# Stage between two large products: shorter chains for the norms, one batch for five token tiles, and another order on three engines

### Which function is being tuned?

```python
def layer(x, mask, weight, bias, W_up, gate_w, expert_bias, lora_A, lora_B):   # x: 8192 tokens x 4096
    bm = mask.reshape(128, 32, 128, 32).sum(axis=(1, 3)) > 0           # 32x32 blocks
    w = (weight.reshape(128, 32, 128, 32) * bm[:, None, :, None]).reshape(4096, 4096)
    x = x + layernorm(layernorm(x) @ w.T + bias)                       # first product
    h = layernorm(x)
    one_hot = eye(4)[argmax(h @ gate_w.T + expert_bias, axis=-1)]
    z = einsum('nh,erh->ner', h, lora_A)
    delta = einsum('neh,ne->nh', einsum('ner,ehr->neh', z, lora_B), one_hot)
    return x + layernorm(h @ W_up.T + delta)                           # second product
# layernorm(x) = (x - mean) / sqrt(var + 1e-5), no scale, no shift
```

### What was edited?

The three later norms form their variance from sums without dividing first (multiply, then one fused multiply and subtract; the square root takes the scale), which is one reduction in place of two operations, and no separate mean; the third norm is applied as subtract and multiply, so it needs no product of mean and reciprocal. The second norm runs for tiles 0, 1, 2 singly and for 3 to 7 as one batch, and its shift is formed for all tiles at the end. Each norm is split into a head and a reciprocal, with other work possibly between them. `FIRST`, the positions of transposes, gates and squares, and the lists of VectorE and ScalarE are reordered. The first loads of x for the residual wait for the mask chunk of their own slot rather than for the last one.

```diff
@@ -26,7 +26,8 @@
 NCH = JN * KC // CK
 RING = 12
 
-FIRST = [(j, i) for i in range(6) for j in range(3)] + [(0, 6), (1, 6), (0, 7), (2, 6), (1, 7), (2, 7)]
+FIRST = [(0, 0), (1, 0), (0, 1), (1, 1), (2, 0), (2, 1)] + [(j, i) for i in range(2, 5) for j in range(3)] + \
+    [(0, 5), (1, 5), (0, 6), (2, 5), (1, 6), (0, 7), (2, 6), (1, 7), (2, 7)]
 LAST = [(13, 0), (14, 0), (13, 1), (14, 1), (15, 0), (15, 1)] + [(j, i) for i in range(2, 8) for j in (13, 14, 15)]
 ATTN = [(j, i) for j in range(JN) for i in range(TC)]
 FFN = FIRST + [(j, i) for j in range(3, 13) for i in range(TC)] + LAST
@@ -36,7 +37,11 @@
 TILE_END = [max(POS[3 if t < JN else 5, t % JN, i] for i in range(TC)) + 1 for t in range(2 * JN)]
 TILE_HEAD = [min(POS[3 if t < JN else 5, t % JN, i] for i in range(TC)) for t in range(2 * JN)]
 ROW_END = [max(POS[5, j, i] for j in range(JN)) for i in range(TC)]
-F0 = [8, 11, 14, 17, 20, 23, 26, 28]
+TR_A = [5, 7, 10, 13, 16, 19, 21, 24]
+TR_B = [6, 8, 11, 14, 17, 20, 22, 25]
+SQ_A = [0, 0, 0, 9, 12, 15, 18, 21]
+SQ_B = [0, 0, 0, 10, 13, 16, 19, 22]
+GATE = [7, 9, 12, 15, 18, 21, 23, 26]
 
 
...
+        acc_v = acc[:, :].rearrange("p (s i j) -> p s i j", s=2, j=16)
+        SUM, SQ, VAR, SD, R, C = range(6)
+        s2 = lambda f, i, n: st2[:, f * 8 + i:f * 8 + i + n]
+        s3 = lambda f, i: st3[:, i * 6 + f:i * 6 + f + 1]
+        s4 = lambda f, i: st4[:, i * 7 + f:i * 7 + f + 1]
+        LN2_SET = [(0, 1), (1, 1), (2, 1), (3, 5)]
...
@@ -184,7 +190,7 @@
                 for h in range(2):
                     s = (i % 2) * 2 + h
                     if i < 2:
-                        e.wait_ge(v_seg, NCH)
+                        e.wait_ge(v_seg, NCH - 3 + s)
                     else:
                         e.wait_ge(v_n3, 2 * (i - 2) + h + 1)
                         e.wait_ge(a_sq3, 2 * (i - 2) + h + 1)
@@ -379,16 +385,17 @@
                     mid_tensor(e, r, 8 + n, transposes, gates)
 
         def mid_tensor(e, r, p, transposes, gates):
-            if p == F0[r] - 2:
+            if p == TR_A[r]:
+                e.wait_ge(v_n3, 2 * r + 1)
+                transposes(TC + r, mo[:, r * 4096:(r + 1) * 4096], (0, 1))
+            if p == TR_B[r]:
+                e.wait_ge(v_n3, 2 * r + 2)
+                transposes(TC + r, mo[:, r * 4096:(r + 1) * 4096], (2, 3))
+            if p == GATE[r]:
                 if r == 0:
                     e.wait_ge(d_ag, 16)
                     e.wait_ge(v_bm, NCH)
                 gates(r)
-            if p == F0[r] - 4:
-                e.wait_ge(v_n3, 2 * r + 2)
-                transposes(TC + r, mo[:, r * 4096:(r + 1) * 4096], (0, 1))
-            if p == F0[r] - 3:
-                transposes(TC + r, mo[:, r * 4096:(r + 1) * 4096], (2, 3))
 
...
-            def stat_head(sm, base, s, a_sum, a_sq):
-                e.wait_ge(sm, base + 2)
-                e.tensor_scalar(s[:, 0:1], a_sum, 1.0 / D, None, ALU.mult).then_inc(sm, 1)
-                e.wait_ge(sm, base + 3)
-                e.tensor_mul(s[:, 3:4], s[:, 0:1], s[:, 0:1]).then_inc(sm, 1)
-                e.wait_ge(sm, base + 4)
-                e.scalar_tensor_tensor(s[:, 3:4], in0=a_sq, scalar=1.0 / D, in1=s[:, 3:4],
-                                       op0=ALU.mult, op1=ALU.subtract).then_inc(sm, 1)
-
-            def stat_tail(sm, base, s, rq, i):
-                e.reciprocal(rq[:, 2 * i:2 * i + 1], s[:, 4:5]).then_inc(sm, 1)
-                e.wait_ge(sm, base + 6)
-                e.scalar_tensor_tensor(rq[:, 2 * i + 1:2 * i + 2], in0=s[:, 0:1], scalar=-1.0,
-                                       in1=rq[:, 2 * i:2 * i + 1], op0=ALU.mult, op1=ALU.mult).then_inc(sm, 1)
-
-            def ln2(i):
-                s = st2[:, (i % 2) * 5:(i % 2 + 1) * 5]
-                e.wait_ge(v_ev, POS[3, JN - 1, i] + 1)
-                e.wait_ge(a_q, POS[3, JN - 1, i] + 1)
-                if i >= 2:
-                    e.wait_ge(v_s2, 7 * (i - 1))
-                e.reduce_sum(s[:, 1:2], acc_s[:, i * 16:(i + 1) * 16], axis=AX.X).then_inc(v_s2, 1)
-                e.reduce_sum(s[:, 2:3], acc_q[:, i * 16:(i + 1) * 16], axis=AX.X).then_inc(v_s2, 1)
-                stat_head(v_s2, 7 * i, s, s[:, 1:2], s[:, 2:3])
-                e.wait_ge(a_sd2, i + 1)
-                stat_tail(v_s2, 7 * i, s, rq2, i)
+            def ln2(g):
+                i, n = LN2_SET[g]
+                e.wait_ge(v_ev, POS[3, JN - 1, i + n - 1] + 1)
+                e.wait_ge(a_q, POS[3, JN - 1, i + n - 1] + 1)
+                e.reduce_sum(st2[:, 0:16].rearrange("p (f i) -> p f i", i=8)[:, :, i:i + n],
+                             acc_v[:, :, i:i + n, :], axis=AX.X).then_inc(v_s2, 1)
+                e.wait_ge(v_s2, 4 * g + 1)
+                e.tensor_mul(s2(VAR, i, n), s2(SUM, i, n), s2(SUM, i, n)).then_inc(v_s2, 1)
+                e.wait_ge(v_s2, 4 * g + 2)
+                e.scalar_tensor_tensor(s2(VAR, i, n), in0=s2(SQ, i, n), scalar=float(D), in1=s2(VAR, i, n),
+                                       op0=ALU.mult, op1=ALU.subtract).then_inc(v_s2, 1)
+
+            def ln2_r(g):
+                i, n = LN2_SET[g]
+                e.wait_ge(a_sd2, g + 1)
+                e.reciprocal(s2(R, i, n), s2(SD, i, n)).then_inc(v_s2, 1)
 
             def residual(i, h):
                 n = (i % 2) * 2 + h
                 e.wait_ge(d_xr[n], 16 * (i // 2 + 1))
-                e.wait_ge(v_s2, 7 * i + 7)
-                if i >= 2:
-                    e.wait_ge(v_s3, 7 * (i - 1))
-                e.scalar_tensor_tensor(out=xhalf(i, h), in0=mohalf(i, h), scalar=rq2[:, 2 * i:2 * i + 1],
+                e.wait_ge(v_s2, 4 * min(i, 3) + 4)
+                e.scalar_tensor_tensor(out=xhalf(i, h), in0=mohalf(i, h), scalar=s2(R, i, 1),
                                        in1=xhalf(i, h), op0=ALU.mult, op1=ALU.add,
-                                       accum_out=sums_h[:, n:n + 1]).then_inc(v_res, 1)
+                                       accum_out=hs3[:, 4 * i + h:4 * i + h + 1]).then_inc(v_res, 1)
 
             def ln3(i):
-                s = st3[:, (i % 2) * 5:(i % 2 + 1) * 5]
-                n = (i % 2) * 2
                 e.wait_ge(v_res, 2 * i + 2)
                 e.wait_ge(a_sq3, 2 * i + 2)
-                e.tensor_add(s[:, 1:2], sums_h[:, n:n + 1], sums_h[:, n + 1:n + 2]).then_inc(v_s3, 1)
-                e.tensor_add(s[:, 2:3], ss_h[:, n:n + 1], ss_h[:, n + 1:n + 2]).then_inc(v_s3, 1)
-                stat_head(v_s3, 7 * i, s, s[:, 1:2], s[:, 2:3])
+                e.reduce_sum(st3[:, i * 6:i * 6 + 2], hs3[:, 4 * i:4 * i + 4].rearrange("p (f h) -> p f h", h=2),
+                             axis=AX.X).then_inc(v_s3, 1)
+                e.wait_ge(v_s3, 5 * i + 1)
+                e.tensor_mul(s3(VAR, i), s3(SUM, i), s3(SUM, i)).then_inc(v_s3, 1)
+                e.wait_ge(v_s3, 5 * i + 2)
+                e.scalar_tensor_tensor(s3(VAR, i), in0=s3(SQ, i), scalar=float(D), in1=s3(VAR, i),
+                                       op0=ALU.mult, op1=ALU.subtract).then_inc(v_s3, 1)
+                e.tensor_scalar(s3(C, i), s3(SUM, i), 1.0 / D, None, ALU.mult).then_inc(v_s3, 1)
+
+            def ln3_r(i):
                 e.wait_ge(a_sd3, i + 1)
-                stat_tail(v_s3, 7 * i, s, rq3, i)
+                e.reciprocal(s3(R, i), s3(SD, i)).then_inc(v_s3, 1)
 
             def apply3(i):
-                e.wait_ge(v_s3, 7 * i + 7)
+                e.wait_ge(v_s3, 5 * i + 5)
                 for h in range(2):
-                    e.tensor_scalar(out=mohalf(i, h), in0=xhalf(i, h), scalar1=rq3[:, 2 * i:2 * i + 1],
-                                    scalar2=rq3[:, 2 * i + 1:2 * i + 2], op0=ALU.mult,
-                                    op1=ALU.add).then_inc(v_n3, 1)
+                    e.tensor_scalar(out=mohalf(i, h), in0=xhalf(i, h), scalar1=s3(C, i),
+                                    scalar2=s3(R, i), op0=ALU.subtract,
+                                    op1=ALU.mult).then_inc(v_n3, 1)
 
             def gate(i):
                 b = 6 * i
@@ -518,24 +518,33 @@
...
+            def c2_all():
+                e.wait_ge(v_s2, 16)
+                e.scalar_tensor_tensor(s2(C, 0, 8), in0=s2(SUM, 0, 8), scalar=-1.0 / D, in1=s2(R, 0, 8),
+                                       op0=ALU.mult, op1=ALU.mult).then_inc(v_s2, 1)
+
...
@@ -565,41 +574,55 @@
             e.wait_ge(d_eb[1], 16)
             evict(J, 0)
             ln2(0)
+            ln2_r(0)
             residual(0, 0)
             evict(J, 1)
             residual(0, 1)
+            evict(J, 2)
             ln2(1)
-            evict(J, 2)
+            ln2_r(1)
             ln3(0)
+            ln3_r(0)
             apply3(0)
+            residual(1, 0)
+            ln2(2)
             evict(J, 3)
-            residual(1, 0)
+            residual(1, 1)
+            ln2_r(2)
             evict(J, 4)
-            residual(1, 1)
+            ln3(1)
+            ln3_r(1)
             evict(J, 5)
-            ln2(2)
-            ln3(1)
+            apply3(1)
```

(127 more changed lines are left out.)

### Where does the old version spend its time?

One profiled execution on the slowest core, in us unless ns is written; L12 is line 12 of the kernel. 1 busy time (PEld: TensorE's weight loads), 2 busy tenths in 40 slices (PEclk: granted clock), 3 DMA queues, 4 the chain that ended last, 5 costly groups with the idle time before them and its releaser, 6 DMA issues.

```text
span 1148.2 us, 22947 instructions; the slowest of 8 cores (1126.7 to 1148.2 us)
## 1 busy us (share of the span) xinstructions
PE 987.1 (86%) x9160; PEld 872.0 (76%) x9160; DVE 527.5 (46%) x836; ACT 332.1 (29%) x921; POOL 85.5 (7%) x165
## 2 busy tenths in 40 slices
PE   0325799999999999999766889899999999999880
PEld 0324688888888888888655778788888888888770
DVE  4654877777777777776662552000000000004443
ACT  2855111111111111111533655222222222224443
POOL 0001000000111100000000000200000000000000
PEclk9856999999999999999887989999999999999895
DMA  7999689999999999996996754973333333335898
GB/s 241 299 295 236 179 194 229 235 231 227 212 242 227 224 226 226 222 231 152 255 290 173 270 212 181 144 146 74 74 74 74 74 74 74 74 74 147 258 311 326
DMA packets 43065, 221.27 MB, mean 193 GB/s; under 512 B 5456, under 2 KB 8016, under 8 KB 24528
## 3 DMA queue, kind: packets, MB, share of 16 engines
q0 software_dynamic: 21648, 68.72, 36.5%
q1 hardware_dynamic: 18720, 134.29, 35.7%
q10 hardware_dynamic: 2592, 16.78, 3.5%
HBM read 254.94 MB, written 33.55 MB: 251 GB/s over the span
## 4 chain that ended last, share of the span: by engine, by line
PE 67%; DMA 20%; DVE 5%; issue 4%; ACT 2%; SPq 1%; POOL 0%; DVEq 0%; ACTq 0%; POOLq 0%
PE pm L287 63%; DMA y<-stage 6%; DMA mo<-x 5%; DMA wr<-bu 5%; DMA biasb<-bias 3%; DMA stage<-x 2%; PE pt L273 2%; DVE bnst L399 1%; PE pm L335 1%; DVE psj L414 1%; DVE stage L538 1%; DMA stage<-xmid 1%; ACT fm L615 1%; ACT stage L661 1%; DVE stage L472 0%
## 5 line engine op out<-in xcount | busy, mean ns | idle before, releaser
L287 PE MATMUL pm<-wr,fm 128*128 128x256 bf16 x8192 | 933.3, 276 | 23.3 <-DMA wr<-bu 15.3
L287 PEld LDWEIGHTS pm<-wr,fm 128*128 128x128 bf16 x8192 | 803.8, 99 | 126.1 <-issue 25.3
L623 ACT ACTIVATE junk<-mo 128x256 bf16<-128x256 bf16 x128 | 53.3, 416 | 376.3 <-DVE mo L435 376.3
L527 DVE TENSOR_REDUCE st<-acc_s 128x1 f32<-128x16 f32 x8 | 1.3, 163 | 325.9 <-ACT junk L652 325.9
L427 DVE TENSOR_TENSOR wr<-wr,bm 128x2048 bf16<-128x2048 bf16 x64 | 146.7, 2292 | 7.0 <-DVE bm L423 0.5
L414 DVE TENSOR_REDUCE psj<-stage 128x64 bf16<-128x2048 int32 x64 | 146.0, 2281 | 0.2
L646 ACT ACTIVATE mo<-pm 128x256 bf16<-128x256 f32 x128 | 49.0, 383 | 306.1 <-PE pm L335 306.1
L273 PE MATMUL pt<-identb,wr 128*128 128x128 bf16 x256 | 28.4, 291 | 79.2 <-ACT fm L615 54.0
L435 DVE SCALAR_TENSOR_TENSOR mo<-pm,biasb 128x256 bf16<-128x256 f32 x128 | 54.2, 424 | 87.5 <-PE pm L287 85.1
L273 PEld LDWEIGHTS pt<-identb,wr 128*128 128x128 bf16 x256 | 23.1, 131 | 84.0 <-issue 82.2
L227 POOL DMA_DIRECT2D wr<-bu x64 | 34.3, 546 | 499.3 <-PE pm L335 407.0
(11 more groups left out here) (51 smaller groups left out, 284.3 us busy)
## 6 DMA issues: line engine op xcount, KB each, us to landing
stage<-mw SPq DMA_DIRECT2D x64, 1024.0 KB, 11.6
wr<-bw POOLq DMA_DIRECT2D x64, 512.0 KB, 13.4
wr<-bu POOLq DMA_DIRECT2D x64, 512.0 KB, 9.9
mo<-x SPq DMA_DIRECT2D x16, 1024.0 KB, 23.7
stage<-x SPq DMA_DIRECT2D x16, 1024.0 KB, 11.9
xmid<-stage ACTq DMA_DIRECT2D x16, 1024.0 KB, 12.5
stage<-xmid SPq DMA_DIRECT2D x16, 1024.0 KB, 7.2
y<-stage SPq DMA_DIRECT2D x16, 1024.0 KB, 11.2
```

What stands on the lines that cost most here:

```text
L287: ins = e.matmul(bank[:, 0:NS], fm[:, k * 1024 + i * 128:k * 1024 + (i + 1) * 128], slot(4 * t + c)[:, u * NS:(u + 1) * NS], start=(k == 0 ...
L623: e.activation(junk[:, :], moblk(j, i), AF.Square, accum_out=accq(j, i)).then_inc(a_q, 1)
```

### How long did it take before?

| What | Value |
|---|---|
| Time, median of 3 runs | 1153.68 us (1153.57 to 1155.41) |
| The profiled execution | 1149.96 us |
| Span of its slowest core (core 2) | 1148.2 us |
| Spans of the eight cores | 1126.7 to 1148.2 us |
| Busy: TensorE, VectorE, ScalarE, GpSimd | 987.1, 527.5, 332.1, 85.5 us |
| Chain that ended last: TensorE, DMA, VectorE, issue | 67%, 20%, 5%, 4% |
| Reciprocals of the norms (L449), 24 of them | 3.9 us busy, 52.7 us idle ahead of them, ended by the square root on ScalarE (L610) |

### Faster or slower?

The changed kernel takes 1119.62 us (median of 4 runs, 1118.32 to 1120.82); the kernel before took 1154.55 us beside it, and the ratio is 0.97 (95% interval 0.9678 to 0.9723). The profiled execution took 1120.75 us, and its slowest core (core 5) has a span of 1119.2 us. Between the two profiled executions the difference is smaller, 1149.96 - 1120.75 = 29.2 us, as the one of the kernel before was 3.7 us shorter than its median and that of the changed kernel 1.1 us longer.

The account below looks back on a forecast made before the run. Bound by TensorE's waits between the products, not matmuls: 10 us (weights), 10 (gate), 5.2 (ScalarE copy) and 3 of 5.1 (z) make 28, plus 2 for the clock; expected 1124 us, 1108 to 1141 with 8 chances in 10.

Parts of the forecast that it names:

- the 13.0 us of gate waits: TensorE's waits between products for the gate's result; moving second norms of tiles 3 to 7 off VectorE's chain saves 10 us.
- The block order: Second product: two blocks that need no new weights go before the third column tile; no separate size given.
- The earlier x loads: Loads of x for tiles 0 and 1 start up to three mask chunks earlier, in idle DMA time; no separate size.
- the transposes of the first token tiles stand later: On TensorE, between the products: their input and copies are then ready; no separate size given.
- Saved operations on VectorE by themselves count for nothing: Fewer VectorE operations, taken alone, were to give no gain in time.
- the wait for weights: TensorE's 15.3 us of waits, about 11 at the second product's third block; 10 us were to go.
- the copy by ScalarE: TensorE's waits between the products for a ScalarE copy, 5.2 us; all 5.2 were to go.
- a clock that falls less: TensorE's granted clock between the products: 2 us gained, from two groups of eight matmuls losing about 1 us each.
- The feared crowding: Earlier x loads and stores delay second and third column tile weights; two more 5.5 us waits give about 1165 us; slower 0.04.

### Why was the prediction right?

- **Main cause.** Of the parts tried, the largest share of the 34.1 us (1153.68 to 1119.62 us) comes from moving the second norms of tiles 3 to 7 out of the rounds, the repeated stretches of three blocks with one gate each, to a place where no gate stands behind them. With these norms back in the rounds, singly, the kernel took 1137.6 us, 18 to 20 us more, and TensorE waited 12.9 us for the gate in three rounds where the changed kernel doesn't wait. The batch alone, put into the kernel before, took 1141.10 us, 14.1 us less than before. The prediction named this step and counted 10 of the 13.0 us of gate waits; 11.3 went. Of these, 8.6 us stood in the rounds. The rest stood mainly at the gate of tile 0, behind a residual that waits for x; the batch does not touch it (with the batch alone that gate still waited 2.7 to 11.4 us over the eight cores), and the new list of VectorE, with the gate ahead of that residual, removed it, with the x loads late again too.
- **Why it helps: place, not count.** Five single norms at the batch's place took 1120.65 us, as fast as the batch within the intervals. The square root itself took 0.19 us; it was late because ScalarE's list held an eviction, copies and 1.90 us of squares ahead of it, and VectorE's list held the gate behind it. The operations that the batch saves are small: its multiply on five columns took 0.17 us, that of a single norm 0.16. The Trainium skill's page "VectorE: DVE Perf Modes" (section on the TRN2 errata) says that VectorE operations on SBUF pay a fixed extra cost per instruction, which many small ones pay many times; these two numbers agree. At that place the repeated cost showed only as 3.3 us more of waiting for z, once.
- **The block order** is the second cause: with the old order of the first 24 blocks (and one copy of z moved, which that order needs) the kernel took 1131.88 us, 12 to 14 us lost, and TensorE waited 18.2 us for three chunks of the third column tile. **The earlier x loads** are the third: with them alone undone it took 1127.50 us, 8 to 10 us lost, the DMA share at 520 to 540 us fell from 1.01 to 0.55, the third tile's last chunk was used 10.6 us later on the slowest core, and the gate's result was waited for 5.4 us in place of 1.7. The prediction had both steps. The three losses add up to 38 us or more, more than 34.1, so the parts share some of the time.
- **What no run undid.** The prediction also had the transposes of the first token tiles stand later, and the waits of 2.74 and 5.16 us for them went. The last column tile of the first product, where they stood, took 38.9 us before and 29.5 after (medians of the cores), a part of which is work that only moved. With the batch, the block order, the x loads or the short chains undone one at a time it still took 29.5 to 31.0 us. No one of these brings the old length back, which points to what all those kernels kept, the places of the transposes and the new lists; what these are worth in the whole time was not tried.
- **"Saved operations on VectorE by themselves count for nothing"** held to some 2 us: with the old long chains back in the new order the kernel took 1119.45 us against 1119.62.
- **Terms that were mis-sized.** First, 10 us were to come off the wait for weights; 15.3 - 11.4 = 3.9 did. The last chunk of the third column tile was used 9.0 us earlier, counted from the start of the stage (78.8 us before, 69.8 after), but TensorE arrived earlier too, since the last column tile of the first product took 29.5 us in place of 41.1 on the slowest core, so the wait moved rather than went. Second, the copy by ScalarE was to give back all of 5.2 us; the wait at the first tile's transposes did go, but one of 3.64 us came at those of a later tile, and 3.9 + 0.8 us of such waits remain. Third, the wait of 2.7 us for the third norm's result went and was not counted. Idle time thus fell by 22.1 us, not 28.
- **The clock was worth 11 us, not 2.** The prediction added 2 us for a clock that falls less. The same 1585 matmuls of the stage were busy for 154.37 us before and for 143.47 after, as the granted clock rose from 0.89 to 0.97. The estimate took two groups of eight matmuls; in fact the granted clock before was below 1.00 in every 20 us window from 560 to 680 us (0.67 to 0.94). This made up for the idle time that stayed, so that 1124 us lay close to 1119.62 partly by luck, two errors of opposite sign.
- **The feared crowding** of the weights by earlier x loads hardly came: the loads went into DMA time that stood idle (a DMA share of 0.54 became 1.01), and the last chunk of the third column tile was 37.5 us on its way against 35.8.

### What carries over to other kernels?

Where several engines work through fixed lists, look for a tiny operation that stands behind a long list on one engine and ahead of a short, urgent job on another: taking it to a place where nobody waits was worth 14 to 20 us here, making it cheaper nothing that could be measured. Price a wait of TensorE by its idle time and by the slower matmuls behind it, from the busy time of the same number of matmuls in both stretches. When a stage starts at a full DMA system, see first whether transfers can go into idle DMA time ahead of it, and put work that needs no new data ahead of the block that does.

### What did the runs show of the hardware that was not expected?

Some waits were followed by slower matmuls: 32 of them took 3.66 us in rounds with no wait, so eight took 0.92 us, but the eight behind a wait of 7.84 us took 1.86 us at a granted clock of 0.50, the lower of the two levels (1.2 and 2.4 GHz). With the old block order the eight behind waits of 3.92 and 4.95 us took 1.86 us as well. Not every wait did this: behind one of 1.65 us 16 matmuls took 1.92 us, the full rate. A round with no wait was granted 1.00 and took 13.67 us; one of the same make, with a wait of 3.47 us, was granted 0.96 and took 17.85, so 4.2 us for a wait of 3.5.

A chunk of weights took long to land when x and stores ran beside it: the last chunk of the third column tile was 37.5 us on its way in the changed kernel and 35.8 before, at a DMA share of 1.00 and 0.99, and 48.95 us with the x loads late again, where the median of all such chunks of the changed kernel was 9.8 us. The 7.8 us of wait that remain for it are the largest left in the stage; whether another order of the transfers would remove them was not tried.
